# A decoder in one launch: constant products, two late scatters and the first expert rows

**Profiler page.** The page is one execution under the profiler, slowest core; times in us unless marked ns, Lnnn a source line. Parts: engine busy times, 40 slices in busy tenths (PEclk is TensorE's granted clock), DMA queues, the critical chain, the costliest instruction groups (busy, mean ns, idle before and its releaser), DMA issues. The chain is left out here.

```text
span 1370.8 us, 32006 instructions
## 1 busy us (share of the span) xinstructions
PE 1208.5 (88%) x10253; PEld 826.9 (60%) x10253; DVE 1042.2 (76%) x3184; ACT 863.7 (63%) x2474; POOL 555.5 (41%) x831
## 2 busy tenths in 40 slices
PE   3889999999999999988399987999999979998996
PEld 2456666666666666654266654555555556777996
DVE  3477888788888888875678867999999975665465
ACT  2678887878787878764256634666666654453464
POOL 1232334435353534442400027555565312556287
PEclk9999999999999999988599999999999999999999
DMA  6100000001010000000122222013100000000673
GB/s 267 51 17 11 15 17 19 29 17 32 11 32 16 28 17 17 15 13 13 52 74 80 80 70 95 23 37 93 27 24 21 1 3 1 17 17 27 169 209 97
DMA packets 71490, 63.54 MB, mean 46 GB/s; under 512 B 10510, under 2 KB 61586, under 8 KB 70688
## 3 DMA queue, kind: packets, MB, share of 16 engines
q1 hardware_dynamic: 62768, 45.27, 11.3%
q0 software_dynamic: 6400, 12.63, 3.0%
q10 hardware_dynamic: 2160, 3.60, 0.8%
HBM read 43.00 MB, written 18.98 MB: 45 GB/s over the span
## 5 line engine op out<-in xcount | busy, mean ns | idle before, releaser
L767 PE MATMUL e_bank_turned<-c_matrices,e_probs 128*128 128x128 f32 x1024 | 165.9, 286 | 16.3 <-ACT e_probs_t L999 9.0
L693 POOL TENSOR_TENSOR e_rstd<-e_var_eps,c_minus_half 128x1 f32<-128x1 f32 x128 | 71.2, 572 | 253.6 <-DVE e_var_eps L1040 252.9
L999 ACT ACTIVATE e_probs_t<-e_bank_turned 128x512 f32<-128x512 f32 x256 | 155.1, 606 | 16.0 <-PE e_bank_turned L767 14.6
L1127 DVE TENSOR_REDUCE e_neg_max<-e_bank_scores 128x4 f32<-128x512 f32 x160 | 109.6, 685 | 50.8 <-PE e_bank_scores L810 50.4
L767 PEld LDWEIGHTS e_bank_turned<-c_matrices,e_probs 128*128 128x128 f32 x1024 | 116.6, 145 | 40.0 <-issue 16.1
L777 PE MATMUL e_bank_mix<-e_probs_t,e_values 128*32 128x128 f32 x2048 | 113.2, 294 | 15.6 <-ACT e_probs_t L999 14.8
L958 ACT ACTIVATE e_probs<-e_scores,e_neg_max 128x128 f32<-128x128 f32 x384 | 123.3, 410 | 1.1 <-DVE e_neg_max L1163 1.1
L1771 ACT ACTIVATE d_probs_t<-d_bank_turned 128x512 f32<-128x512 f32 x128 | 77.2, 603 | 66.0 <-PE d_bank_turned L1648 66.0
L953 ACT ACTIVATE e_probs<-e_scores 128x512 f32<-128x512 f32 x128 | 82.1, 642 | 42.0 <-DVE e_scores L1160 40.2
L696 POOL TENSOR_TENSOR e_k_by_place<-e_q_k_k,c_matrices 128x512 f32<-128x512 f32 x64 | 66.7, 1042 | 102.8 <-DVE e_q_k_k L1171 102.8
L1753 ACT ACTIVATE d_probs<-d_scores 128x512 f32<-128x512 f32 x128 | 81.0, 632 | 40.6 <-DVE d_scores L1794 38.9
(11 more groups left out here) (330 smaller groups left out, 3289.2 us busy)
## 6 DMA issues: line engine op xcount, KB each, us to landing
streamed<-in_s_up SPq DMA_DIRECT2D x36, 258.0 KB
m_rows<-scratch_sorted SPq DMA_DIRECT2D x72, 64.0 KB
scratch_expert_out<-m_y SPq DMA_DIRECT2D x72, 64.0 KB
sorted_rows<-scratch_sorted SPq DMA_DIRECT2D x40, 65.0 KB, 2.4
e_x_in<-in_x SPq DMA_DIRECT2D x32, 64.0 KB, 1.9
e_ctx_in<-in_ctx SPq DMA_DIRECT2D x32, 64.0 KB, 2.1
up<-in_m_wgv SPq DMA_DIRECT2D x1, 2048.0 KB
up_b<-in_m_bgv SPq DMA_DIRECT2D x1, 2048.0 KB
```

Of the source, the lines that this page charges most:

```text
L767: last = nc.tensor.transpose(turned_bank[:, j * P:(j + 1) * P], pr[k % 3][:, j, :], c["ident"][:])
L999: nc.scalar.activation(pt[k % 2][:], turned_bank[:], ACT.Copy).then_inc(probs_t_ready, 1)
L1127: nc.vector.tensor_reduce(nmax[k % 4][:], bank, AX.X, ALU.max, negate=True).then_inc(max_ready, 1)
```

**Old kernel.**

- median of 3 runs: 1365.14 us
- the profiled execution's own time: 1372.58 us
- its span: 1370.8 us
- mean granted TensorE clock: 0.965 of full
- TensorE busy: 1208.5 us (88%)
- VectorE busy: 1042.2 us (76%)
- ScalarE busy: 863.7 us (63%)
- GpSimd busy: 555.5 us (41%)
- encoder ends, experts begin: near 684 us
- recurrence ends, last stage begins: near 1280 us

**Computes.**

```python
x = _layernorm(x + _L0_attn_ref(...)); x = _layernorm(x + _L0_xattn_ref(x, ctx, ctx, ...))
x = _layernorm(x + _L0_ffn_ref(x, ...))     # 8 experts, 2 per token
x = _layernorm(x + _L1_attn_ref(x, ...))
x = _layernorm(x + _L1_xattn_ref(...))      # recurrence over 128 steps
x = _layernorm(x + _L1_ffn_ref(x, ...))     # 8 experts, 1 per token

def step(carry, xs):                        # the recurrence
    r, state = carry
    qt, kt, vt = xs
    r = decay * r + kt * vt
    inp = (qt * r).reshape(B, D) @ Wi.T + bi
    gate = sigmoid(inp @ Wg.T + bg)
    state = tanh((gate * state + (1.0 - gate) * inp) @ A.T + inp @ Bm.T)
    return (r, state), state @ Wo.T + bo

def _moe(x):                                # layer 0: the two best of 8
    topv, topi = top_k(x @ Wg.T, 2)
    h = silu(x @ W1[e].T + b1[e]) * (x @ W2[e].T + b2[e])
    return sum of the two experts' h @ W3[e].T + b3[e], weighted by softmax(topv)

def _switch(t):                             # layer 1: the best of 8
    routes = argmax(softmax(t @ switch_w + switch_b))
    return (gelu(t @ w1[e] + b1[e]) @ w2[e] + b2[e]) * route_prob_max
```

**Modification.** The encoder's SyncE waits for the table, the pads and the scatters, and then loads the first four sorted tiles for the experts of layer 0, into buffers that both stages share; the expert stage loads from the fifth on. In the recurrence the scatters of tiles 24 and 25, which stood ahead of the last tile's variance and power, stand behind its shift. The constant products of the recurrence end at tick 167 instead of 175, the ten wide ones behind them go, and so do the four at the last stage's head.

```diff
@@ phase_encode, sync
             write_pads(sp, c["zeros"], table, scr["sorted0"], 0)
-            pads_written(sp, table, 0)
+            sp.wait_ge(tabled, 1)
+            first_rows = load_registers(sp, "e_first", kept["tile_row"][0:1, 0:SLOTS], EXPERTS * REGION - P)
+            for half in range(2):
+                pads_written(sp, table, half)
+            for s in range(SLOTS):
+                sp.wait_ge(r["scattered"][s], 32 * (GROUPS - 2))
+            for i in range(GROUPS - 2, GROUPS):
+                for s in range(GROUP_SIZE[i]):
+                    sp.wait_ge(r["scattered"][scatter_slot(i, s)], 32)
+            for k in range(SLOTS):
+                sp.dma_start(experts0["rows"][k][:], scr["sorted0"][bass.ds(first_rows[k], P), :]).then_inc(experts0["rows_loaded"][k], 16)
@@ phase_encode, vector
             dve_table(nc, dve, c, keep["route0"], table)
+            dve.sem_inc(tabled, 1)
@@ phase_experts, sync
-                if k < tiles:
+                if SLOTS <= k < tiles:
@@ phase_recurrent, gpsimd
-                if n == TILES - 2:
-                    scatter(TILES - 8)
-                    scatter(TILES - 7)
                 if n in (7, 15, 23, 27):
                     pool.drain()
-            for n in range(TILES - 6, TILES):
+            for n in range(TILES - 8, TILES):
@@ phase_recurrent, tensor
-                if tick >= P - STEPS - 6:
+                if P - STEPS - 6 <= tick < P + 40:
                     stream(nc, c, front[:, 0:P])
-            pe.wait_ge(rows_ready, ROUTED)
-            for _ in range(10):
-                stream(nc, c, front[:, 0:2 * P])
@@ phase_last, tensor
             pe.wait_ge(keep["experts_loaded"], loaded)
-            for _ in range(4):
-                stream(nc, c, sums[1][:, 0:2 * P])
```

More of the change, by code:

```diff
@@ L652, in phase_encode @@
         var_ready, rstd_ready = [sem(f"var{k}_ready") for k in range(4)], [sem(f"rstd{k}_ready") for k in range(4)]
-        links, buffers_set = sem("links"), sem("buffers_set")
+        links, buffers_set, tabled = sem("links"), sem("buffers_set"), sem("tabled")
         table = table_buffers(nc, ctx, keep["route0"], "t0", table0)
@@ L1247, in expert_buffers @@
     resident = dict(streamed=ring(nc, ctx, "streamed" + tag, [P, FF1 + BLOCKS1], UPS),
-                    rows=ring(nc, ctx, "sorted_rows" + tag, [P, ROW1], ROWS_RING)) if not up else dict(up=sb("up", [P, EXPERTS, FF1]), up_b=sb("up_b", [P, EXPERTS, FF1]))
+                    rows=ring(nc, ctx, "sorted_rows" + tag, [P, ROW1], ROWS_RING)) if not up else dict(up=sb("up", [P, EXPERTS, FF1]), up_b=sb("up_b", [P, EXPERTS, FF1]),
+                    rows=ring(nc, ctx, "sorted_rows" + tag, [P, P], AHEAD), rows_loaded=[nc.alloc_semaphore(f"rows0_loaded{s}") for s in range(AHEAD)])
     return dict(down=sb("down", [P, EXPERTS, down, P]), down_b=sb("down_b", [P, EXPERTS, P]), **resident)
@@ L1280, in phase_experts @@
         blocks = hidden // P
-        rows, rowsT, pre, h, hT, y = (sb("rows", [P, P], AHEAD), sb("rowsT", [P, P]), sb("pre", [P, FF1]), sb("h", [P, hidden]),
+        rows, rows_loaded = e["rows"], e["rows_loaded"]
+        rowsT, pre, h, hT, y = (sb("rowsT", [P, P]), sb("pre", [P, FF1]), sb("h", [P, hidden]),
                                       sb("hT", [P, hidden]), sb("y", [P, P]))
-        rows_loaded, y_saved = [sem(f"rows_loaded{s}") for s in range(AHEAD)], [sem(f"y_saved{s}") for s in range(SLOTS)]
+        y_saved = [sem(f"y_saved{s}") for s in range(SLOTS)]
         rows_transposed, rowsT_ready, up_done, pre_ready = (sem("rows_transposed"), sem("rowsT_ready"), sem("up_done"),
```

**Forecast.** Two stage boundaries were taken to matter, with TensorE busy without a gap behind both. 1365.1 less 4.5 at the last stage and 1.0 at the experts' head gave about 1359.6 us; predicted 1359.8, between 1356.3 and 1363.3.

**After the run.** The edit hardly moved the run time (-0.18%).

| | before | after |
|---|---|---|
| median | 1365.59 us (1362.18 to 1367.07, 13 runs) | 1363.00 us (1360.81 to 1365.36, 13 runs) |
| span of the profiled execution | 1370.8 us | 1363.6 us |
| its own time | 1372.58 us | 1365.36 us |

The ratio is 0.9982, 95% interval 0.9975 to 0.9990: the change gains 2.5 us, between 1.4 and 3.4. The two profiled spans differ by more, 7.2 us, since the stages that the change doesn't touch differ as well: from the first expert stage's last sum to the recurrence's last step (decoder attention and recurrence) before took 449.3 us, after 445.8, and every later trace of this study 445.4 to 446.2.

A forecast was written before the change was run, and what follows sets the result against it.

The forecast's parts named there:

- within 0.2%: Case for the whole kernel: time within 0.2% of before, chance 0.13, against 0.82 for faster and 0.05 for slower.
- The scatters free the counting by about 3 us: Recurrence's end: two scatters moved behind the last shift, where ScalarE waits 3.10 us, free counting, table and pads by about 3 us.
- SyncE's first row load moves 2.8 us: Recurrence's end: last scatter moves only 0.5 us but lands early enough; row load goes from 1275.12 to about 1272.3.
- TensorE starts 1.4 us behind SyncE's last issue: Last stage's head: SyncE's four issues end at 1274.3, and the first transpose comes at about 1275.7 instead of 1282.6.
- The idle TensorE costs 2 to 3 us by its clock: Last stage: TensorE idles some 6 us, and the clock's restart costs 2 to 3 us, leaving 4.5 us net there.
- With fewer products SyncE sets the barrier: Last stage's head: the barrier stops waiting for constant products ending near 1279.7; the first transpose comes 7 us earlier.
- The first rows in the encoder gain 1 us: First experts' head: early loads take about 2 us off, four issues delay the barrier about 1.7 us; 1 us expected.

**Why the prediction had the direction right and the size wrong.**

The forecast was 1359.8 us, some 5.5 us less; the change gave 2.5 us (1363.0 after 1365.6), or 0.18%, where "within 0.2%" had been given a chance of 0.13. The main cause of what was measured: moving the two scatters behind the last shift makes the kernel 3.8 us faster when it is made alone, because the counting, and with it the constant products that held the barrier, end earlier: by its trace the products end 5.2 us earlier against the last recurrent step, and the last stage's first sum comes 3.8 us earlier. The other two parts take some of that back or add nothing.

- **The scatters free the counting by about 3 us.** Right: against the last recurrent step, the last normalised tile came 3.2 us earlier and the pads behind the counting 3.9 us.
- **SyncE's first row load moves 2.8 us. This step failed.** It took for granted that the last scatter, whose issue moves only 0.5 us, would land early enough. The row load moved 1.3 us: SyncE waited until the last scatter had landed, 4.6 us behind its issue. The trace of the kernel before already had this: its last scatter took 4.9 us to land, near 1274.3, hidden behind a wait for the pads that ended only after it. Issued half a microsecond earlier and landing as slowly, it would have let the row load start at 1273.8 at best (an estimate), 1.3 us earlier, where the forecast had 1272.3. Why it lands late was found by two runs. Scatters issued ahead of the pads landed mostly in 2.3 us in the same trace, and the last four, in flight with eight pad writes of 65 KB, took 3.7 to 4.7 us. With the pads, and the expert blocks behind them, held back until the scatters had landed, the same four took 2.3 to 2.4 us; with only the expert blocks held back, they still took 3.5 to 5.7. So the move put all four of them beside the pads, but the last one had been beside them before. The Trainium skill, "DMA: Bandwidth & Descriptors", section "Latency and other measured facts", puts access to the device memory at 0.2 us on average and 2 us at high load; the trace agrees in direction, with 4.7 us against 2.3 for a scatter while the pads are written.
- **TensorE starts 1.4 us behind SyncE's last issue.** Right: 1.3 us.
- **The idle TensorE costs 2 to 3 us by its clock.** Right: with the constant products gone it idled 8.7 us (6 were forecast), the granted clock fell from 1.00 (2.4 GHz) to 0.50 (1.2 GHz), and from first transpose to first sum took 7.37 us. With 15 wide products put back into that gap, none of which held the barrier, it took 4.98 us at clock 1.00: a price of 2.4 us. The kernel so filled took 1359.7 us, 4.6 us under before. The Trainium skill, "TensorE: Matmul & The Clock Gate", section "What's actually happening", says that "the default state is throttled, and activity releases the throttle"; the trace agrees, as it shows 0.50 behind the gap and 1.00 again once TensorE was working.
- **With fewer products SyncE sets the barrier. This was true, but the products did not have to go for it.** Once the scatters had moved, with all products kept, the products ended at 1266.1 in the trace, 1.3 us ahead of the end of SyncE's row load at 1267.4: SyncE held the barrier already. What the products' removal brought was 1.65 us at the first transpose, about the time of the four at the last stage's head, against 2.4 us of clock: 0.8 us lost at the first sum (29.55 us behind the last step in the change, 28.79 with the scatters alone). The times point the same way, 1363.0 us for the change and 1360.5 with the scatters alone, though their intervals overlap. Without the scatters' move, cutting the products gained 0.6 us, within the error. The forecast had weighed the products only together with the scatters; this did not make its sum too high, but it hid that one part of the change works against it.
- **The first rows in the encoder gain 1 us. This step failed.** They gained nothing: with this part alone 1365.15 us, a ratio of 1.0003 (0.9991 to 1.0015). That VectorE's return table would become the limit was foreseen; its price was set too low. The four load issues took 2.3 us, not 1.7, and the barrier came 2.4 us later behind the table of the tiles than in the kernel before (3.2 us later than in two other traces without this part). Behind the return table VectorE spent 0.95 us more before its first sum, which had been hidden while it waited for TensorE.

The traces account for the difference: at the last stage 3.0 us were gained where 4.5 were forecast, with the row load's 1.5 us as the miss, and at the first expert stage none where 1.0 was. The remaining half microsecond between 3.0 us by the trace and 2.5 us by the times is inside the interval.

**What to carry to other kernels.**

When two edits both loosen the same barrier, don't add their gains: work out which wait ends last once the first is in, and ask what the second still buys there. Constant products that keep TensorE's clock cost nothing as long as they end before the barrier's true holder; cut only those that reach beyond it. Of a transfer, the landing counts and not the issue: read it from the trace even where another wait hides it, as the last scatter's 4.9 us were hidden here behind the pads, and ask what it will be in flight with.

**What the hardware showed that was not expected.**

The scatters of 128 rows, indirect DMAs into device memory, landed mostly in 2.3 to 2.8 us, single ones in up to 4.0. The last four took 3.5 to 5.7 us where eight writes of 65 KB were in flight from two other queues; where the two scatters had not moved, the last one took 4.7 to 5.0 us beside the same writes. With those writes held back all four took 2.3 to 2.4 us.

At the last stage's head, TensorE's idling of 1.4 to 2.4 us left the granted clock at 1.00, and idling of 6.9 to 8.7 us brought it to 0.50. The length of a gap isn't all: during the counting, where the scatters had not moved, 2.7 us without work in the kernel before and 2.4 us in the one with only the products cut brought it to 0.50 too. What the low clock cost differed between runs: the head took 6.65 us with the products cut alone, 7.37 in the change and 7.74 with the expert blocks later, against 4.95 to 4.98 at full clock. Stages that no kernel of this study touched differed by 3.5 us between the trace of before and all others, more than the whole effect that was measured; only repeated times and distances within a trace could tell it.
